# Squares, the V copy and the weight stores change engines in an attention and FFN layer

## The edit

The stores of the cast q, k and v weights are issued by SyncE, not GpSimd. The copy of the transposed V out of PSUM goes from VectorE to ScalarE. The six squares at the end of each chunk go from ScalarE to VectorE, as products.

```diff
                 if i >= 2:
-                    dss[i % 2].wait(V, wspill[i % 2])
+                    dsq[i % 2].wait(V, wspill[i % 2])
                 castv.append(sv.inc(V.tensor_copy(
                     wqx[i % 2][:, 0:4 * H], stg[i % 2][:, 0:4 * H])))
-                sv.wait(G, castv[-1])
+                sv.wait(SY, castv[-1])
                 for k4 in range(4):
                     tix = wh * KC + b * 4 + k4
-                    wspill[i % 2] = dss[i % 2].inc(G.dma_start(
+                    wspill[i % 2] = dsq[i % 2].inc(SY.dma_start(
...
-                        ss.wait(TE, sqk)
+                        sv.wait(TE, sqk)
...
-                            sv.wait(TE, trv)
+                            ss.wait(TE, trv)
...
-                            st.wait(V, vtuse)
-                            trv = sv.inc(V.tensor_copy(
+                            st.wait(S, vtuse)
+                            trv = ss.inc(S.copy(
                                 VD4[:, j * 4:j * 4 + 4, :, 0:64],
                                 ptrV[:, :].rearrange("p (t g c) -> p t g c", g=2, c=64)))
...
-                        st.wait(S, nbmm)
-                        sv.wait(S, rolast)
-                        S.activation(sqb[:, 0:128], qview[:, 0:1024:8], AF.Square)
...
-                        sq_k = ss.inc(S.activation(sqb[:, 448:512],
-                                                   kview[:, 1536:2048:8], AF.Square))
+                        st.wait(V, nbmm)
+                        sv.wait(V)
+                        V.tensor_tensor(sqb[:, 0:128], qview[:, 0:1024:8],
+                                        qview[:, 0:1024:8], op=OP.mult)
...
+                        sq_k = sv.inc(V.tensor_tensor(
+                            sqb[:, 448:512], kview[:, 1536:2048:8],
+                            kview[:, 1536:2048:8], op=OP.mult))
```

More of the change, by code:

```diff
@@ L301, in quant_weight @@
                 dss[1].wait(V)
+                dsq[0].wait(V)
+                dsq[1].wait(V)
                 for c in range(nbatch):
@@ L329, in build_nc @@
             quant_weight(w2t_h, HC, H, 2, w2qt_sp)
-            for s_ in (dstg[0], dstg[1], dss[0], dss[1], dc):
+            for s_ in (dstg[0], dstg[1], dss[0], dss[1], dsq[0], dsq[1], dc):
                 s_.wait(SY)
@@ L526, in build_nc @@
                                 src, rt1[:], rt2[:], op=OP.add))
-                        st.wait(S, nbmm)
-                        sv.wait(S, rolast)
-                        S.activation(sqb[:, 0:128], qview[:, 0:1024:8], AF.Square)
[L530 to L533, removed]
-                        sq_k = ss.inc(S.activation(sqb[:, 448:512],
-                                                   kview[:, 1536:2048:8], AF.Square))
+                        st.wait(V, nbmm)
+                        sv.wait(V)
+                        V.tensor_tensor(sqb[:, 0:128], qview[:, 0:1024:8],
+                                        qview[:, 0:1024:8], op=OP.mult)
+                        V.tensor_tensor(sqb[:, 128:192], qview[:, 1024:1536:8],
+                                        qview[:, 1024:1536:8], op=OP.mult)
+                        V.tensor_tensor(sqb[:, 192:256], qview[:, 1536:2048:8],
+                                        qview[:, 1536:2048:8], op=OP.mult)
+                        V.tensor_tensor(sqb[:, 256:384], kview[:, 0:1024:8],
+                                        kview[:, 0:1024:8], op=OP.mult)
+                        V.tensor_tensor(sqb[:, 384:448], kview[:, 1024:1536:8],
+                                        kview[:, 1024:1536:8], op=OP.mult)
+                        sq_k = sv.inc(V.tensor_tensor(
+                            sqb[:, 448:512], kview[:, 1536:2048:8],
+                            kview[:, 1536:2048:8], op=OP.mult))
                         pend_nb[0] = (oc, sq_k)
```

## What the kernel has to compute

```python
def attn(hidden_states, ...):
    q = (hidden_states @ wq + bq).reshape(B, T, NH, HD).transpose(0, 2, 1, 3)
    k = (hidden_states @ wk).reshape(B, T, NH, HD).transpose(0, 2, 1, 3)
    v = (hidden_states @ wv + bv).reshape(B, T, NH, HD).transpose(0, 2, 1, 3)
    q, k = apply_rope(q, k, cos, sin)
    scores = jnp.einsum('bhqd,bhkd->bhqk', q, k) * scale
    attn = jax.nn.softmax(scores, axis=-1)
    out = jnp.einsum('bhqk,bhkd->bhqd', attn, v)
    return out.transpose(0, 2, 1, 3).reshape(B, T, H) @ wo + bo
def ffn(x, ...):
    h = bit_linear(x, w1)
    h = depthwise_conv1d(h, conv_w, conv_b)
    return bit_linear(silu(h), w2)
x = x + layernorm(attn(layernorm(x)))
x = x + layernorm(ffn(layernorm(x)))
```

## Where the time went without the edit

| what | value |
|---|---|
| time, median of 2 runs | 5109.93 us (5105.56 to 5114.29) |
| the profiled execution's own time | 5099.66 us |
| its span, slowest of 8 cores | 5098.1 us (5071.6 to 5098.1) |
| TensorE matmul busy | 2938.8 us (58%) |
| VectorE busy | 2098.9 us (41%) |
| ScalarE busy | 1779.6 us (35%) |
| GpSimd busy | 92.5 us (2%) |
| granted TensorE clock, mean by core | 0.829 to 0.834 |

### One profiled run, no edit

The page is one execution under the profiler, slowest core; times in us unless marked ns, Lnnn a source line. Parts: engine busy times, 40 slices in busy tenths (PEclk is TensorE's granted clock), DMA queues, the critical chain, the costliest instruction groups (busy, mean ns, idle before and its releaser), DMA issues. The chain is left out here.

```text
span 5098.1 us, 42101 instructions; the slowest of 8 cores (5071.6 to 5098.1 us)
## 1 busy us (share of the span) xinstructions
PE 2938.8 (58%) x12366; PEld 1063.7 (21%) x12366; DVE 2098.9 (41%) x3520; ACT 1779.6 (35%) x2171; POOL 92.5 (2%) x134
## 2 busy tenths in 40 slices
PE   0000266687878232366778876321887788177587
PEld 0000122211212111122112211110332333033233
DVE  1342433154454544433343545344444344343433
ACT  0000222676777111222767765121222122142422
POOL 2001000000000000000000000000000000100000
PEclk9999988878988565688888988655998899588788
DMA  6666200000000122200000000123111111423231
GB/s 190 235 222 198 78 19 19 1 3 5 3 3 5 45 75 68 64 19 13 1 3 5 3 5 3 66 77 124 42 50 42 63 46 50 145 77 116 80 117 69
DMA packets 129862, 311.66 MB, mean 61 GB/s; under 512 B 40869, under 2 KB 73701, under 8 KB 125542
## 3 DMA queue, kind: packets, MB, share of 16 engines
q1 hardware_dynamic: 109610, 212.47, 12.7%
q0 software_dynamic: 20032, 96.51, 5.5%
HBM read 206.16 MB, written 98.60 MB: 60 GB/s over the span
## 5 line engine op out<-in xcount | busy, mean ns | idle before, releaser
L667 ACT ACTIVATE ptil<-sc,negM 128x1024 bf16<-128x1024 f32 x1024 | 1056.3, 1141 | 371.1 <-PE sc L606 370.5
L675 PE MATMUL accA<-ptil,vres 128*65 128x512 bf16 x1024 | 455.6, 445 | 155.5 <-DVE tmpB L692 154.5
L603 PE MATMUL sc<-qres,kres 64*128 64x512 bf16 x1024 | 425.4, 416 | 47.2 <-ACT ptil L667 4.5
L606 PE MATMUL sc<-qres,kres 64*128 64x512 bf16 x1024 | 435.4, 426 | 0.0
L677 PE MATMUL accB<-ptil,vres 128*65 128x512 bf16 x1024 | 433.5, 423 | 0.0
L1140 PE MATMUL p2a<-w2q,ring 128*128 128x512 bf16 x1024 | 239.6, 398 | 184.4 <-DVE outt L1157 159.4
L685 DVE COPY lbufA<-accA 1x512 f32<-1x512 f32 x64 | 43.8, 685 | 615.3 <-PE accB L677 606.9
L933 PE MATMUL pwA<-xqd,w1q 128*128 128x512 bf16 x1024 | 244.9, 382 | 45.1 <-DVE hsc L942 45.1
L829 PE MATMUL pw<-ident,xqtm 128*128 128x128 bf16 x256 | 32.4, 306 | 413.0 <-DVE xqtm L820 413.0
L966 ACT ACTIVATE hsb<-pcA,convb_s 128x512 bf16<-128x512 f32 x128 | 88.0, 687 | 522.7 <-PE pcA L957 484.9
L159 ACT ACTIVATE stat<-stat 128x1 f32<-128x1 f32 x128 | 26.0, 203 | 661.8 <-DVE stat L154 661.8
(11 more groups left out here) (205 smaller groups left out, 4418.8 us busy)
## 6 DMA issues: line engine op xcount, KB each, us to landing
hs_sp<-hsb SPq DMA_DIRECT2D x64, 512.0 KB, 2.6
ring<-hs_sp SPq DMA_DIRECT2D x8, 4096.0 KB, 16.3
wstg<-w1t SPq DMA_DIRECT2D x8, 2048.0 KB, 11.1
wstg<-w1t POOLq DMA_DIRECT2D x8, 2048.0 KB, 13.9
wstg<-w2t SPq DMA_DIRECT2D x8, 2048.0 KB, 11.1
wstg<-w2t POOLq DMA_DIRECT2D x8, 2048.0 KB, 15.0
xra<-x SPq DMA_DIRECT2D x32, 512.0 KB, 3.8
xrb<-x SPq DMA_DIRECT2D x32, 512.0 KB, 5.6
```

Of the source, the lines that this page charges most:

```text
L603: TE.matmul(sc[sl][:, 0:512], kc_[0:64, kt * 128:(kt + 1) * 128], qc_[0:64, qc * 512:(qc + 1) * 512], start=True, stop=True, tile_position ...
L606: smmv[g] = st.inc(TE.matmul(sc[sl][:, 512:1024], kc_[64:128, kt * 128:(kt + 1) * 128], qc_[64:128, qc * 512:(qc + 1) * 512], start=True, ...
L667: expv[pl] = ss.inc(S.activation(ptil[pl][:], sc[sl][:], AF.Exp, bias=negM[:, p:p + 1], scale=1.0))
L675: TE.matmul(accA[:], dc4[:, kt, 0:65], ptil[pl][:, 0:512], start=(kt == 0), stop=(kt == NKT - 1))
```

## Timing with the edit

The edit saved 3.3% of the run time.

The kernel after takes 4937.37 us (median of 9 runs, 4928.8 to 4999.69), against 5104.35 us for the kernel before in the same series (median of 8 runs): 167 us less. The ratio is 0.967, 95% interval 0.965 to 0.969. The forecast was 4927 us.

The account below looks back on a forecast made before the run. The prediction took TensorE in the projection to be held up by ScalarE, whose squares stood behind VectorE's rotary work. From 5109.9 us it subtracted 163 us (chunk boundaries) and 20 us (weight stage): 4927 us, range 4885 to 4985 us.

Parts of the forecast that it names:

- The chunk term: Projection: a chunk falls from about 38.8 us to 27.2 us, 11.6 us at each of 14 boundaries, 163 us gained.
- The work: Chunk starts: rotary work and squares, some 15 us, fit on VectorE; the 0.69 us V copy fits in ScalarE's slack.
- The term that was mis-sized: Weight stage: with stores on SyncE, GpSimd's loads start earlier, gaining 20 us of the 72.2 us the second-slot casts waited.
- The slower rival: Weight stage: 24 stores of 11.8 us drain before SyncE's loads, perhaps 250 us new, about 5197 us; slower by over 2%: 0.02.
- The other worry: Projection: whether TensorE keeps its clock when it no longer pauses; a main uncertainty, given no size.

## Afterwards

### Why the prediction was right, and which term was too large

**Main cause.** The kernel became faster because six small squares left ScalarE's program order. There they stood behind a wait for VectorE's rotary work, and everything behind them on ScalarE, the evictions of the next chunk's q, k and v, waited too: ScalarE sat idle for 13.41 us before the first square, and TensorE for 10.62 us. With the squares alone put back on ScalarE, all else of the change kept, the kernel took 5093 us instead of 4937 us, against 5106 us for the kernel before in that series, and the first projection took 316.5 us instead of 238.2 us. Whether squares that stay on ScalarE, but behind the next chunk's evictions, would do as well was not tried.

**The chunk term held.** The prediction took a chunk from about 38.8 us to 27.2 us, 11.6 us at each of 14 chunk starts, 163 us (14 x 11.6 is 162.4). Measured: 27.3 us a chunk, and 79.8 + 79.3 = 159 us in the two projections. The gain has two parts that the trace shows apart. TensorE's wait at a chunk's first slice fell from 10.62 to about 1.14 us, 9.5 us. The other 2.1 us of the 11.6 is time that the slices after the pause took longer at a lower granted clock. In this stretch of the kernel before, around a chunk start at 744.54 us, after a wait of 10.62 us, the clock was 0.50, its lower level of 1.2 GHz (columns: the stretch, its length, busy times of the five engines with counts, granted clock, DMA share, GB/s):

```profile
739.00:748.00 9.00, 3.46 (x12) 1.53 (x13) 2.37 (x6) 3.19 (x9) 0.00 (x0) 0.50 0.00 1
```

After the change the same stage shows 1.00, that is 2.4 GHz, through 130 us on the traced core. The Trainium skill, "TensorE: Matmul & The Clock Gate", Part 1 on the clock gate, says that an idle array falls to 1.2 GHz and comes back to 2.4 GHz after sustained work. This row and the stretch at 1.00 agree. Reading the period from chunk to chunk, rather than the wait alone, was what put both parts into the sum.

**The work fitted where it went.** The prediction said that some 15 us of rotary work and squares fit on VectorE and that ScalarE had slack for the V copy. At one chunk start after, VectorE began the reductions at 721.41 and the last square at 734.53 us, inside a chunk of 27.3 us, and TensorE's ordinary wait stayed at 1.14 us. Both moves were needed: with the V copy alone put back on VectorE, behind the rotary work and the squares, the projections took 20.2 and 19.1 us more and the kernel 4975 us.

**The term that was mis-sized.** The weight stage was to give 20 us; it gave 7.2 us at the first reduction over w1 and 9.7 us at the stage's end. With the stores alone put back on GpSimd the kernel took 4941 us, 4 us more, within its spread. The prediction named the reason and priced it too low: SyncE's own loads queue behind the stores. The timeline of the kernel before, at the same place:

```profile
18.06 2.29 DVE L230 CAST wqa<-wstg 128x4096 bf16<-128x4096 f32 x1 [3.10 <-DMA wstg<-wq]
20.44 0.38 SPq L223 DMA_DIRECT2D wstg<-wk  x1
...
41.90 2.29 DVE L230 CAST wqb<-wstg 128x4096 bf16<-128x4096 f32 x1 [21.55 <-DMA wstg<-wq]
...
72.07 2.29 DVE L230 CAST wqb<-wstg 128x4096 bf16<-128x4096 f32 x1 [25.68 <-DMA wstg<-wk]
```

There SyncE issued its load of wk at 20.44 us, 2.4 us after its slot's cast began. After the change it issued the same load at 43.34 us, 19 us after that cast began at 24.39 us. Only the first second-slot load gained, by its early start: its cast began at 26.59 us instead of 41.90 us. SyncE's load of wo at the end of the chain, once more behind eight stores, lost about half of that again, the last cast beginning at about 114.9 us instead of 122.03 us. With the stores issued by ScalarE instead, which has nothing to do there, that load left at once and the first reduction came at 109.0 us, 21.5 us earlier still. So the gain was there to be had, and the order on one queue kept most of it back.

The forecast missed by 10 us: this term was 10 us too large and the projection's 4 us, while the kernel before took 5104 us in the series of the result and not the 5110 us that the sum began with.

The Trainium skill, "DMA: Bandwidth & Descriptors", section on queues, rings and completion order, says that SyncE and ScalarE each own one row of rings on the same DMA engines, that each ring is worked off in order, and that a DMA engine takes turns between rows. The pair at 30.6 us with SyncE's stores and loads in one row, and at 24.0 us with the stores in ScalarE's, agrees; the trace shows the delay already at the issue, since SyncE issued the load only at 43.34 us.

**The slower rival.** The prediction's strongest case against itself was that 24 stores drain one after another ahead of the loads, some 250 us of new time. Its 11.8 us for each store was the median of twelve of them; the other twelve took 8.3 us to landing. A part of it was seen, 13.4 us to issue the second four stores of a pair; but the loads on GpSimd's queue ran meanwhile, and a pair took 30.6 us, about the 30.2 us between casts (41.90 to 72.07 us) before.

**The clock.** The other worry was that TensorE would lose its clock without pauses. On six cores the first projection took 237.4 to 239.0 us and kept it. On cores 4 and 5 of the traced execution it took 258.7 and 258.5 us. There the granted clock was 0.81, between the two levels, in two stretches, about 625 to 697 us and again 785 to 830 us; no wait of these cores before the V transposes was longer than 1.3 us. What lowered it there, no run here tells.

### What to carry to other kernels

A cheap instruction that waits for a slow engine blocks everything behind it on its own engine: ask of each wait who stands behind it in program order, and put the instruction on the engine that already finishes its input. Follow the work that makes room, too: without the V copy's move the squares would have blocked it in turn. And a load that decides the next stage does not belong on a queue behind stores; here the stores did better on the queue of an engine that issued no loads in that stage (24.0 us a pair) than on one whose next load stood behind them (30.6 us).

### What the runs showed that was not expected

- A short wait was followed by as much loss again at a lower clock: with the V copy back on VectorE, after a wait of 2.89 us, 1.75 us more than usual, the slice behind it took 8.38 instead of 6.70 us at a mean granted clock of 0.80, where the stretches around had 1.00 (2.4 GHz). On that core this came after six of the seven such waits of the first projection, 2.60 to 2.89 us long, and not after the shortest, 2.40 us.
- Four stores of 256 KB in rows of 256 bytes took 2.95 us to issue from SyncE, the next four 13.4 us; from ScalarE the first four took 18.58 us, with no store ahead of them but two loads of 2 MB under way. For so long the engine issued nothing else: SyncE's next load left right behind, at 43.34 us. What sets these times was not tried.
- The kernel after shows 65445 DMA packets under 512 bytes, before 40869: 24576 more, which is 24 stores x 128 partitions x 8 rows. With the stores back on GpSimd's queue it is 40869 again. What these cost by themselves was not tried.
